# A fifth tile held back, and a third layer in plain fp32, in a two-branch graph layer on eight cores

### What does this kernel compute?

```python
def _cxin_conv(x, a, eps, W, b):
    ax = a @ x                                  # 4096x4096 @ 4096x128
    h = ax + (1.0 + eps[0]) * ax
    for i in range(3):
        h = jax.nn.relu(h @ W[i].T + b[i])      # 128x128
    return h
out1 = _cxin_conv(x, adj, eps1, W1, b1)
out2 = _cxin_conv(x2, adj, eps2, W2, b2)
merged = jnp.concatenate((out1, out2), axis=1)
return _layernorm(x + merged @ Wm.T + bm, axis=-1)
```

### Which lines change?

`DEFER` goes from 4 to 5, so the second branch's products of tiles 27, 28 and 29 (in place of 28 and 29) stand before the first layer. The first branch's third layer is a new `layer_plain`, one fp32 matmul per half on `h` itself, without `h_hi` and `h_lo` of the second layer's output. `scale_second` goes from ScalarE to VectorE. The ReLUs of row tiles 1 and 2 of the second layer change engines, and VectorE's third ReLU of the first branch goes ahead of `row_tile_relu(1, 2)`. Both halves of the third layer now stand ahead of the row tiles' third layer.

```diff
@@ -30,7 +30,7 @@
     X_ON_DVE, POOL_COLS = 8, 128
 
 
-    DEFER = 4
+    DEFER = 5
     SMALL_AT = 10
     EPS_AT, RES_AT, MEANS_AT = 20, 10, 13
     X0, A0, H2 = 0, 2 * D, 2 * D + HW
@@ -227,11 +227,6 @@
                 nc.scalar.activation(h[:, half, :], ps_ax[0][:, half * HW:(half + 1) * HW], ACT.Copy,
                                      scale=two_eps[:, 0:1]).then_inc(h_ready[half], 1)
 
-            def scale_second(half):
-
-                nc.scalar.activation(g[:, half * HT:(half + 1) * HT, :], ps_ax[1][:, half * HW:(half + 1) * HW], ACT.Copy,
-                                     scale=two_eps[:, 1:2]).then_inc(g_scaled, 1)
-
             def relu(l):
 
                 act.wait_ge(z_done[0], l + 1)
@@ -267,17 +262,11 @@
             relu(0)
             relu_hi(0)
             round_h(1)
-
-            act.wait_ge(ax_done[1], 1)
-            scale_second(0)
-            scale_second(1)
             relu(1)
             row_tile_relu(0, 0)
-            relu_hi(1)
             row_tile_relu(2, 0)
-            round_h(2)
             row_tile_relu(0, 1)
-            row_tile_relu(2, 1)
+            row_tile_relu(1, 1)
             relu(2)
             row_tile_relu(0, 2)
             row_tile_relu(2, 2)
@@ -341,6 +330,11 @@
                 dve.wait_ge(z_done[1], l + 1)
                 nc.vector.tensor_scalar(h[:, 1, :], ps_z[1][:, 0:HW], bias(0, l), 0.0,
                                         ALU.add, ALU.max).then_inc(h_ready[1], 1)
+
+            def scale_second(half):
+
+                nc.vector.tensor_scalar(g[:, half * HT:(half + 1) * HT, :], ps_ax[1][:, half * HW:(half + 1) * HW],
+                                        two_eps[:, 1:2], None, ALU.mult).then_inc(g_scaled, 1)
 
             def row_tile_relu(q, l):
 
@@ -414,18 +408,17 @@
             relu(0)
             h_low(0, 1)
             h_low(1, 1)
+            dve.wait_ge(ax_done[1], 1)
+            scale_second(0)
+            scale_second(1)
             relu(1)
             row_tile_relu(1, 0)
             row_tile_relu(3, 0)
-            h_low(0, 2)
-            row_tile_relu(1, 1)
-            h_low(1, 2)
+            row_tile_relu(2, 1)
             row_tile_relu(3, 1)
+            relu(2)
             row_tile_relu(1, 2)
-
-            dve.wait_ge(g_scaled, 2)
             centred_to_psum(3)
-            relu(2)
             dve.wait_ge(x_cen_ready, 1)
             sum_rows(0)
             sum_rows(1)
@@ -487,6 +480,12 @@
                 nc.tensor.matmul(dst, w_lo[:, cols], h_hi[:, half, :], start=False, stop=False)
                 nc.tensor.matmul(dst, w_hi[:, cols], h_lo[:, half, :], start=False, stop=True).then_inc(z_done[half], 1)
 
+            def layer_plain(half):
+
+                pe.wait_ge(h_ready[half], LAYERS)
+                nc.tensor.matmul(ps_z[half][:, 0:HW], par[:, weight_cols(0, LAYERS - 1)], h[:, half, :],
+                                 start=True, stop=True).then_inc(z_done[half], 1)
+
             def row_tile_layer(q, l):
 
                 if l == 0:
@@ -535,8 +534,8 @@
                 last = tile_products(t, (0,), stop=t == TILES - 1)
             last.then_inc(ax_done[0], 1)
 
-            tile_products(TILES - 4, (1,))
-            tile_products(TILES - 3, (1,))
+            for t in range(TILES - DEFER, TILES - 2):
+                tile_products(t, (1,))
             layer(0, 0)
             layer(0, 1)
             tile_products(TILES - 2, (1,))
@@ -546,10 +545,10 @@
             for l in range(LAYERS - 1):
                 for q in range(CT):
                     row_tile_layer(q, l)
-            layer(2, 0)
+            layer_plain(0)
+            layer_plain(1)
             row_tile_layer(0, 2)
             row_tile_layer(1, 2)
-            layer(2, 1)
             for t in (0, 1):
                 merge_first(t)
             for t in (0, 1):
```

### What does the profiler show before the change?

How to read it: one execution, slowest core, us unless ns; L and a number is a source line. 1 busy time by engine, 2 the same in 40 slices (tenths; PEclk the granted TensorE clock), 3 DMA queues, 4 the chain that set the end, 5 groups by cost and what they waited for, 6 DMA issues and landing times.

```text
span 62.7 us, 845 instructions; the slowest of 8 cores (62.2 to 62.8 us)
## 1 busy us (share of the span) xinstructions
PE 57.3 (91%) x255; PEld 44.3 (71%) x255; DVE 46.3 (74%) x115; ACT 36.2 (58%) x83; POOL 8.0 (13%) x17
## 2 busy tenths in 40 slices
PE   5969999989999999999999999999999899999600
PEld 1313478576888888888888888888888588999500
DVE  0002687498999899589999799996699575878750
ACT  5402033333696974469966579986590857981840
POOL 1012355222300700000009100000000000000000
PEclk9999999999999999999999999999999999999999
DMA  0599999899999999999999999999400000000013
GB/s 0 165 233 263 251 316 300 235 306 324 355 269 369 357 349 308 288 326 305 284 341 347 327 300 353 348 301 318 175 17 0 0 0 0 10 0 0 0 63 105
DMA packets 5620, 13.49 MB, mean 215 GB/s; under 512 B 624, under 2 KB 1520, under 8 KB 5616
## 3 DMA queue, kind: packets, MB, share of 16 engines
q1 hardware_dynamic: 5616, 13.44, 69.2%
HBM read 13.18 MB, written 0.26 MB: 214 GB/s over the span
## 4 chain that ended last, share of the span: by engine, by line
PE 71%; DMA 15%; DVE 3%; SPq 3%; ACT 2%; issue 1%; DVEq 0%; ACTq 0%
PE ps_ax L462 59%; DMA raw<-in_full 15%; PE ps_g L497 3%; SPq L157 3%; PE ps_z L486 2%; PE ps_ax L497 1%; PE ps_z L487 1%; PE ps_z L488 1%; ACT hi L218 1%; DVE y_out L448 1%; ACT h_first L227 1%; PE ps_ax L511 1%; DVE h_lo L336 1%; ACT y_out L300 1%; PE ps_z L511 1%
## 5 line engine op out<-in xcount | busy, mean ns | idle before, releaser
L218 ACT ACTIVATE hi<-raw 128x512 fp32r<-128x512 f32 (+1 forms) x31 | 18.5, 596 | 10.5 <-DMA raw<-in_full 10.5
L322 DVE TENSOR_TENSOR lo<-raw,hi 128x512 fp32r<-128x512 f32 x31 | 22.0, 708 | 0.6
L462 PE MATMUL ps_ax<-hi 128*128 128x512 f32 x62 | 20.9, 408 | 0.3 <-ACT hi L218 0.3
L462 PE MATMUL ps_ax<-hi,lo 128*128 128x512 f32 x62 | 19.8, 390 | 0.0
L462 PE MATMUL ps_ax<-lo,hi 128*128 128x512 f32 x62 | 19.7, 389 | 0.0
L316 DVE TENSOR_TENSOR lo<-raw,hi 128x256 fp32r<-128x256 f32 x31 | 14.2, 457 | 2.5 <-ACT hi L216 2.2
L462 PEld LDWEIGHTS ps_ax<-hi 128*128 128x128 f32 x62 | 11.8, 192 | 4.1 <-issue 1.0
L216 ACT ACTIVATE hi<-raw 128x256 fp32r<-128x256 f32 x24 | 10.0, 418 | 7.8 <-DMA raw<-in_full 7.5
L462 PEld LDWEIGHTS ps_ax<-lo,hi 128*128 128x128 f32 x62 | 11.6, 188 | 2.5
L462 PEld LDWEIGHTS ps_ax<-hi,lo 128*128 128x128 f32 x62 | 11.6, 188 | 2.5
L312 DVE CAST hi<-raw 128x256 fp32r<-128x256 f32 x7 | 2.2, 320 | 7.0 <-DMA raw<-in_full 7.0
(11 more groups left out here) (66 smaller groups left out, 37.7 us busy)
## 6 DMA issues: line engine op xcount, KB each, us to landing
raw<-in_full SPq DMA_DIRECT2D x31, 384.0 KB, 11.0
par<-in_params SPq DMA_DIRECT2D x2, 192.0 KB, 9.6
raw<-in_first SPq DMA_DIRECT2D x1, 256.0 KB, 7.9
out<-y_out SPq DMA_DIRECT2D x2, 128.0 KB, 1.7
raw<-in_second SPq DMA_DIRECT2D x1, 128.0 KB, 9.9
par<-in_params SPq DMA_DIRECT2D x1, 128.0 KB, 9.1
par<-in_params SPq DMA_DIRECT2D x1, 68.0 KB, 11.6
```

The lines of the kernel that those rows point to most:

```text
L218: nc.scalar.activation(hi[:, s, cols], raw[:, r, cols], ACT.Copy).then_inc(hi_ready, 1)
L322: nc.vector.tensor_tensor(lo[:, s, A0:], raw[:, r, A0:], hi[:, s, A0:].bitcast(F32), ALU.subtract).then_inc(lo_ready, 1)
L462: return nc.tensor.matmul(ps_ax[b][:], x_part[:, s, x], adj_part[:, s, A0:], start=False, stop=stop)
```

### How long did it take before?

| | us |
|---|---|
| time, median of 3 runs | 64.69 (64.34 to 65.24) |
| time of the profiled execution | 64.55 |
| its span, slowest core (all cores) | 62.8 (62.2 to 62.8) |
| TensorE (PE) busy | 57.3, 91% of the span |
| VectorE (DVE) busy | 46.3, 74% |
| ScalarE (ACT) busy | 36.2, 58% |
| share of the chain that ended last, TensorE | 71% |
| share of the chain, DMA | 15% |

### What happened to the run time?

The edit hardly moved the run time (-0.47%).

| | before | changed |
|---|---|---|
| time, median | 64.82 us (20 runs) | 64.44 us (20 runs) |
| ratio, 95% interval | | 0.9953 [0.9934, 0.9972] |
| time of the profiled execution | 64.55 us | 64.27 us |
| span, slowest core (all cores) | 62.8 (62.2 to 62.8) us | 62.5 (61.8 to 62.5) us |
| TensorE busy | 57.3 us, 91% | 56.0 us, 90% |

The changed kernel is 0.30 us faster (64.82 x 0.0047), by the interval 0.18 to 0.43 us. The forecast was 64.25 us and 0.45 us. The ratio is taken from the fast runs of both kernels alone, and not from the two medians, which lie 0.38 us apart.

A forecast was written before the change was run, and what follows sets the result against it. The prediction took TensorE to bound the last third of the span. It summed -0.3 (first layer), -0.35 (row tiles and their ReLUs) and +0.2 (fp32 layer) to about -0.45 us of 64.69 us: 64.25 us, range 63.75 to 64.9 us.

The forecast's parts named there:

- The first layer's waits: TensorE's waits at the first layer's two halves: both go with nine held products, 0.15 to 0.35 us, summed as -0.3.
- the first half's wait: First layer's matmul waits 0.21 us because six held products run out before the first low parts are there.
- The second half's wait: First layer's second half waits about 0.15 us more, 0.26 us where 0.11 is plain.
- The last tile's low part: Needed sooner with a fifth held tile: ends at 47.10 us, asked for at about 47.4 us, so just fits.
- the loads ended: In the last third of the span the loads have ended and the chain of waits is nearly all matmuls.
- the forecast's way to slower: Late-split last tile stalls TensorE, scaling on VectorE delays row tiles' ReLUs, plain layer's 0.2 us stays: 65.2 us.
- The fp32 third layer: Third layer on TensorE: 0.9 us for both halves in fp32 against 0.7 us, +0.2 us.
- the gain of the row tiles: Row tiles and their ReLUs, served sooner without rounding and subtraction: -0.35 us; second layer took 0.85 us, needs 0.67.
- a gap at the switch of operand type: At the start of the third layer's stage: the switch of operand type and its gap go; no separate size given.
- The tail after the merge is unchanged: After the merge at the kernel's end: no change in time.
- The scaling on VectorE: Second branch's scaling on VectorE, idle there 0.70 us, frees ScalarE for the first half's ReLU: neutral to 0.2 us better.

### Why the time fell, and by less than forecast

**The main cause.** The changed kernel is 0.30 us faster (0.18 to 0.43), 0.5%, because the fifth held tile covers the first branch's way through ScalarE and VectorE. With six held products TensorE came to the first layer before its low parts were ready; with nine it comes 0.4 us after the first of them. Start to start, the wait ahead of the layer fell from 0.60 to 0.23 us and the layer from 0.92 to 0.71 us, together 0.58 us. With the fifth tile alone the kernel took 64.28 us against 64.74 us, and those 0.58 us arrived whole at the last store. The rest of the change, taken together, works against it: without the fifth tile it took 65.08 us against 64.74 us.

**The first layer's waits, forecast at 0.15 to 0.35 us together and entered as 0.3: right in mechanism, half in size.** They measured 0.58 us. The mis-sized term is the first half's wait, taken as 0.21 us. It cost 0.45 us: 0.37 us before the layer's first matmul, and 0.08 us more because the second matmul began 0.19 us after the first in place of 0.12. The second half's wait was forecast at 0.15 us and measured 0.13 us. The mis-sizing came from the profile's idle column: the row says that TensorE idled 0.21 us ahead of the layer. A matmul's record lasts 0.39 us, while the next one may start 0.227 us after it. Counted from start to start the time lost there was 0.60 - 0.23 = 0.37 us. The Trainium skill says in "Perfetto Trace Analysis", section "Identifying the Most-Contended Engine", that the matmul busy share is no good measure of how close a kernel is to its roofline, because pipelined matmuls look smaller in the trace. Here it misleads too, but the other way: the record of 0.39 us is longer than the step of 0.227 us, so that the idle time beside it comes out too small.

**The last tile's low part was forecast to "just fit", ready at 47.10 us and asked for at about 47.4 us: on most cores it fits with room, and on some it does not.** In the kernel before, the product that reads it starts at 47.91 us; 0.68 us sooner is 47.23 us and not 47.4, and over the eight cores the room so worked out is -0.07 to 0.60 us. Nor had the loads ended by the last third of the span, from 42 us on, as the forecast said: the DMA engines are busy until about 44 us, and in the changed kernel ScalarE waited 0.19 us for the last tile's data and took it up at 44.81 us. In the changed kernel's profiled execution the low part ended at 46.47 us and the product that reads it started at 47.62 us, and on none of the eight cores was there a wait in the last 77 products. But in the profiled executions of the three other kernels with five held tiles, 5 of 24 cores waited 0.2 to 0.6 us for the low parts of the last two tiles, and in the two kernels with four held tiles none of 16. In two of those three executions the slowest core was one that had waited (0.50 and 0.27 us). So the forecast's way to slower exists, and is part of what the fifth tile costs in some executions. That it explains why the fifth tile alone measured 0.42 us where the undisturbed stages have 0.58 us is likely but not shown; the interval (0.23 to 0.60) holds both.

**The fp32 third layer, forecast at +0.2 us on TensorE, with the row tiles 0.35 us faster in exchange: the gain of the row tiles was half of that, and this step failed.** The cost of the layer was nearly right: in the chain two fp32 halves took 0.86 us where six matmuls of 0.12 us had taken 0.72 us, +0.14 us. The row tiles' second layer gained 0.18 us (0.85 to 0.67), because ScalarE no longer rounds activations between two of its ReLUs. The forecast had just these 0.18 us from its rows and took as much again, from a gap at the switch of operand type and from the moved scaling. The scaling gave nothing, and there was no such gap: in the kernel before it was 0.23 us from the last record of the row tiles to the second matmul of the third layer, the plain 0.11 and 0.12. So from the first row tile to the merge the whole came to 3.22 us against 3.26 us, a gain of 0.04 us and not 0.15. The Trainium skill gives four passes for true fp32 ("FP8 and Floating Point Precision", section "TensorE Precision Notes"). The trace agrees in time, if an fp32r product is one pass, which no run here shows: a column took 1.68 ns in fp32 (0.43 us for 256) and 0.44 ns in fp32r (0.227 us for 512), 3.8 to one.

**"The tail after the merge is unchanged": true, but nothing was said of the merge itself, and there the change lost 0.23 us.** From the first merge matmul to the last it took 2.51 us in place of 2.28 us. The second merge matmul writes into the buffer that row tile 0's last ReLU reads. In the kernel before, the other half's third layer stood between that tile's product and the merge and covered the ReLU. The change put both halves ahead of the row tiles, and TensorE waited: 0.49 us between two merge pairs in place of 0.30. With the half put back in between (and VectorE's ReLUs in the matching order) the kernel took 64.00 us against 64.74 us, 0.72 us faster (0.60 to 0.85), and the merge took 2.22 us in place of 2.51. So the loss in the merge came from the order and not from the fp32 form. The two orders were put back together; which of them does how much was not tried.

**The scaling on VectorE, forecast as neutral to 0.2 us better: neutral.** With it back on ScalarE the kernel took 64.53 us against 64.88 us, a ratio of 0.9951 in place of 0.9953, and every stage was within 0.02 us of the changed kernel's.

So the forecast of 0.45 us stands near the measured 0.30 us partly by luck, as two errors cancelled: 0.28 us too little at the first layer, and 0.35 us too much behind it (a gain of 0.15 us forecast for the fp32 layer with the row tiles, and a loss of 0.2 us in the trace of the kernel that left the fifth tile out).

### What carries over to other kernels?

Work held back to cover a latency should last as long as the whole way through the other engines, here about 1.8 us from the last product of the sum to the first low part (47.62 to 49.46 us), and the lost time at its end is read from start to start of the matmuls. When a stage is reordered, write down for each buffer that is used again which reader has to be done, and what TensorE does meanwhile: moving one filler of 0.43 us out from between cost 0.29 us two steps later (2.51 us in place of 2.22). Where a change has several parts, run them apart even when the whole is faster: here one part gave more than the whole, and one order turned the rest, by the trace, from a loss of 0.20 us into a gain of 0.08 us beside the fifth tile alone.

### What did the runs show of the hardware?

- An fp32 product of 128 columns takes two matmul records 0.11 us apart, as long together (0.22 us) as one fp32r product of 512 columns (0.227 us start to start), at a granted clock of full level.
- Three fp32r matmuls of 256 columns that follow one another without a wait begin 0.12 us apart, 0.36 us for the three; one plain fp32 product of the same columns takes 0.43 us. Where TensorE had waited for the operand, the second matmul began 0.18 to 0.20 us after the first.
- A start can mislead as well as a duration. In the third layer of the kernel before, the first matmul's record begins 0.03 us after the one ahead of it, where 0.11 us is plain, and the next one 0.20 us later. Together that is 0.23 us, as without a wait, though a step of 0.20 us by itself looks like a loss of 0.08 us.
- The stages of all six kernels repeat within about 0.02 us on nearly all cores when they are counted from one TensorE instruction, while the spans of the cores of one execution differ by 0.6 to 0.9 us.
